# A GRU step's recurrent product in three parts instead of two

**Trace summary.** The page is one execution under the profiler, slowest core; times in us unless marked ns, Lnnn a source line. Parts: engine busy times, 40 slices in busy tenths (PEclk is TensorE's granted clock), DMA queues, the critical chain, the costliest instruction groups (busy, mean ns, idle before and its releaser), DMA issues.

```text
span 483.7 us, 18726 instructions; the slowest of 8 cores (473.2 to 483.7 us)
## 1 busy us (share of the span) xinstructions
PE 355.6 (74%) x8412; PEld 271.5 (56%) x8412; DVE 237.0 (49%) x991; ACT 150.8 (31%) x602; POOL 28.7 (6%) x42
## 2 busy tenths in 40 slices
PE   3055999777799999888887666666666666666664
PEld 2012434433679899787576555555555555555553
DVE  3464443654433334331455655555555555555554
ACT  1002235366323223412232332333323323323332
POOL 8200000000011001120000000000000000000000
PEclk9555557979999999998899999999999999999998
DMA  2423619996000000000000000000000000000000
GB/s 69 118 80 91 210 57 281 332 283 193 1 1 1 2 1 1 1 1 0 3 5 4 3 4 5 4 4 4 4 4 5 4 3 4 5 3 4 5 4 24
DMA packets 12294, 22.12 MB, mean 46 GB/s; under 512 B 2450, under 2 KB 9590, under 8 KB 11958
## 3 DMA queue, kind: packets, MB, share of 16 engines
q1 hardware_dynamic: 11904, 20.82, 14.0%
q10 hardware_dynamic: 310, 0.10, 0.1%
HBM read 19.43 MB, written 1.44 MB: 43 GB/s over the span
## 4 chain that ended last, share of the span: by engine, by line
DVE 19%; PE 19%; ACT 11%; issue 3%; DVEq 0%
PE ps L1739 18%; DVE work L1824 7%; ACT work L1788 5%; ACT work L1790 5%; DVE work L1833 5%; DVE work L1825 5%; DVE work L1827 2%; PE ps L1730 1%; PE ps L1779 0%; DVE gi L1809 0%; DVE work L1840 0%; PE ps L1736 0%; DVEq L1723 0%; DVE ps L1819 0%
## 5 line engine op out<-in xcount | busy, mean ns | idle before, releaser
L1739 PE MATMUL ps<-w_hh,work 128*2 128x128 f32 (+1 forms) x4096 | 108.0, 246 | 72.8 <-DVE work L1833 72.8
L1739 PEld LDWEIGHTS ps<-w_hh,work 128*2 128x2 f32 x4096 | 82.6, 85 | 98.1 <-DVE work L1833 96.5
L1739 PE MATMUL ps<-gi,ident 128*2 128x64 f32 (+1 forms) x3072 | 80.3, 237 | 0.8 <-DVE ps L1819 0.8
L1786 ACT ACTIVATE work<-work 128x4 f32<-128x4 f32 x128 | 26.5, 207 | 163.5 <-DVE work L1824 163.5
L1824 DVE STREAM_TRANSPOSE work<-ps 128x64 f32<-128x64 f32 x128 | 32.3, 252 | 68.2 <-PE ps L1739 68.0
L1739 PEld LDWEIGHTS ps<-gi,ident 128*2 128x2 f32 x3072 | 62.0, 85 | 2.4 <-DVE ps L1819 1.2
L1833 DVE TENSOR_TENSOR_SCAN work<-work 128x12 f32<-128x12 f32 x128 | 23.4, 183 | 35.2 <-ACT work L1790 35.2
L1822 DVE STREAM_TRANSPOSE work<-ps 128x64 f32<-128x64 f32 x128 | 35.9, 280 | 0.7 <-PE ps L1739 0.7
L1825 DVE STREAM_TRANSPOSE work<-ps 128x64 f32<-128x64 f32 x128 | 33.6, 262 | 0.0
L904 DVE TENSOR_REDUCE cols<-ps 128x2 f32<-128x512 f32 x32 | 21.2, 688 | 24.5 <-PE ps L401 24.0
L401 PE MATMUL ps<-ring 75*128 75x256 bf16 x64 | 18.5, 413 | 18.5 <-DMA ring<-k_scratch 17.2
(11 more groups left out here) (188 smaller groups left out, 417.1 us busy)
## 6 DMA issues: line engine op xcount, KB each, us to landing
big<-in_L_cond_qkv_w SPq DMA_DIRECT2D x1, 6144.0 KB, 24.4
ring<-in_L_cond_out_w SPq DMA_DIRECT2D x1, 2048.0 KB, 29.3
ring<-in_L_cond_ffn_w SPq DMA_DIRECT2D x2, 1024.0 KB, 23.0
cond_w<-in_L_cond_ada_w SPq DMA_DIRECT2D x1, 1536.0 KB, 6.9
ring<-q_scratch SPq DMA_DIRECT2D x4, 288.0 KB
ring<-k_scratch SPq DMA_DIRECT2D x4, 288.0 KB
k_scratch<-work SPq DMA_DIRECT2D x4, 192.0 KB, 6.3
w_qkv<-in_L_cond_W_qkv SPq DMA_DIRECT2D x1, 768.0 KB, 7.6
```

The source lines that it names most:

```text
L1739: return nc.tensor.matmul(m.ps[SLAB * j:SLAB * j + B, g + t % 2, 0:w.free_size()], state, w, tile_position=(0, SLAB * j), skip_group_check ...
L1786: nc.scalar.activation(rz.rearrange("p (c s) -> p c s", s=2)[:, :, 1], r_cols[:, 0:COLS], ACT.Sigmoid).then_inc(pair_s, 1)
```

**Old kernel.**

| what | us |
| --- | --- |
| median of 3 runs (lowest, highest) | 486.89 (485.93, 487.45) |
| span of the profiled execution, core 1, the slowest | 483.7 |
| spans of all cores | 473.2 to 483.7 |
| PE busy | 355.6 |
| VectorE busy | 237.0 |
| ScalarE busy | 150.8 |

**Task.**

```python
def cell(h, x):
    gi = x @ W_ih + b_ih
    gh = h @ W_hh + b_hh
    i_r, i_z, i_n = jnp.split(gi, 3, axis=-1)
    h_r, h_z, h_n = jnp.split(gh, 3, axis=-1)
    r = jax.nn.sigmoid(i_r + h_r)
    z = jax.nn.sigmoid(i_z + h_z)
    n = jnp.tanh(i_n + r * h_n)
    h_new = (1.0 - z) * n + z * h
    return (h_new, h_new)
xs = jnp.swapaxes(inputs, 0, 1)
_, hs = jax.lax.scan(cell, initial_state, xs)
```

**Modification.**

`RH` is split into `R` and `HID`, each with 64 columns, a pair of banks and a semaphore. The groups of `gates` come in the order reset, candidate, update. The candidate's input share moves from banks of its own into the second 64 columns of the update gate's banks, so its injection and the update gate's become one group of 128 columns, and the update group of `gates` waits until that share has been transposed out. VectorE's order of transposes stays.

```diff
--- before.py
+++ after.py
@@ -1699,23 +1699,23 @@
     z3 = w.take(3 * COLS)
     npre = w.take(2 * COLS)
     res = w.take(B * D)
-    names = ("gru_bias gru_gi_ps gru_later_ps gru_gi gru_zeroed gru_first gru_injected gru_rn_ps gru_z_ps gru_ni_turned "
+    names = ("gru_bias gru_gi_ps gru_later_ps gru_gi gru_zeroed gru_first gru_injected gru_r_ps gru_h_ps gru_z_ps gru_ni_turned "
              "gru_r_turned gru_z_turned gru_r_and_hidden gru_n_and_z gru_npre gru_state gru_back_ps gru_summed gru_stored").split()
-    (bias_s, gi_ps, later_ps, gi_s, zeroed, set_s, injected, rn_ps, z_ps, ni_turned,
+    (bias_s, gi_ps, later_ps, gi_s, zeroed, set_s, injected, r_ps, h_ps, z_ps, ni_turned,
      r_turned, z_turned, pair_s, nz_s, npre_s, state_s, back_ps, summed, stored) = [sem(x) for x in names]
 
-    RH, Z, NI, GI, LATER = 0, 2, 4, 4, 6
+    R, HID, Z, GI, LATER = 0, 2, 4, 4, 6
     GATES = ((0, 2 * D), (2 * D, 3 * D))
     PIECES = 3 * D // P
     piece = lambda i: m.ps[:, LATER + i // 4, i % 4 * P:(i % 4 + 1) * P]
     bank = lambda g, t: m.ps[:, g + t % 2, 0:UNITS]
-    hidden = lambda t: m.ps[:, RH + t % 2, UNITS:2 * UNITS]
+    added = lambda t: m.ps[:, Z + t % 2, UNITS:2 * UNITS]
 
     spread = lambda v: v.rearrange("p (c k) -> p k c", k=KT)
     half = lambda s: halves.rearrange("p (c k s) -> p k c s", k=KT, s=2)[:, :, :, s]
 
     w_quads = m.w_hh[:].rearrange("p k (g j f) -> p k j g f", g=3, j=QUADS)
-    w_rh, w_z = w_quads[:, :, :, 0:3:2], w_quads[:, :, :, 1]
+    w_r, w_z, w_h = w_quads[:, :, :, 0], w_quads[:, :, :, 1], w_quads[:, :, :, 2]
 
     triples = lambda t: states[:, STRIDE * (t + 1):STRIDE * (t + 1) + 3 * COLS]
     triple = lambda t: triples(t).rearrange("p (c s) -> p c s", s=3)
@@ -1746,16 +1746,18 @@
                     pe.wait_ge(gi_s, 2 if h == 0 else 2 + PIECES)
                 if t >= 2:
                     pe.wait_ge(z_turned, t - 1)
-                for g, f in ((RH, slice(0, 2)), (Z, 2), (NI, 3)):
+                for g, f in ((R, 0), (HID, 1), (Z, slice(2, 4))):
                     for j in range(QUADS):
-                        mm = product(g, t, j, m.ident[:, at::STEPS], gi[:, h, j, f], start=True, stop=(g == NI))
+                        mm = product(g, t, j, m.ident[:, at::STEPS], gi[:, h, j, f], start=True, stop=False)
                 mm.then_inc(injected, 1)
 
             def gates(t):
                 if t > 0:
                     pe.wait_ge(state_s, t)
                 state = triple(t).rearrange("p (b k) s -> p k b s", k=KT)
-                for g, w_g, done in ((RH, w_rh, rn_ps), (Z, w_z, z_ps)):
+                for g, w_g, done in ((R, w_r, r_ps), (HID, w_h, h_ps), (Z, w_z, z_ps)):
+                    if g == Z:
+                        pe.wait_ge(ni_turned, t + 1)
                     for k in range(KT):
                         for j in range(QUADS):
                             mm = product(g, t, j, state[:, k, :, 1], w_g[:, k, j], start=False, stop=(k == KT - 1))
@@ -1776,7 +1778,7 @@
             every = states.rearrange("p (t s) -> p t s", s=STRIDE)
             for b in range(B):
                 for k in range(KT):
-                    mm = nc.tensor.transpose(m.ps[:, RH + b, k * P:(k + 1) * P], every[:, 2:N + 2, 3 * (KT * b + k) + 1], m.ident[:])
+                    mm = nc.tensor.transpose(m.ps[:, R + b, k * P:(k + 1) * P], every[:, 2:N + 2, 3 * (KT * b + k) + 1], m.ident[:])
                 mm.then_inc(back_ps, 1)
 
         @block.scalar
@@ -1801,7 +1803,7 @@
             v.memset(z3.rearrange("p (c s) -> p c s", s=3)[:, :, 1], -1.0)
             v.tensor_copy(triple(0)[:, :, 1], m.h0[:].rearrange("p b k -> p (b k)")).then_inc(set_s, 1)
 
-            v.memset(m.ps[:, 0:NI, 0:2 * UNITS], 0.0)
+            v.memset(m.ps[:, 0:Z, 0:UNITS], 0.0)
 
             gated = lambda t: t.rearrange("p (g j f) -> p g j f", j=QUADS, f=UNITS)
             for c, ((lo, hi), slots) in enumerate(zip(GATES, (slice(0, 3, 2), slice(3, 4)))):
@@ -1816,13 +1818,14 @@
                 v.tensor_tensor(gi[:, 1, i % 2 * 2:i % 2 * 2 + 2, (0, 2, 3)[i // 2]], piece(i).rearrange("p (j f) -> p j f", f=UNITS),
                                 m.gi_bias[:, 0, i * P:(i + 1) * P].rearrange("p (j f) -> p j f", f=UNITS), ALU.add).then_inc(gi_s, 1)
 
-            v.memset(m.ps[:, NI:NI + 2, 0:UNITS], 0.0).then_inc(zeroed, 1)
+            v.memset(m.ps[:, Z:Z + 2, 0:2 * UNITS], 0.0).then_inc(zeroed, 1)
             for t in range(N):
                 dve.wait_ge(injected, t + 1)
-                v.transpose(half(1), bank(NI, t)).then_inc(ni_turned, 1)
-                dve.wait_ge(rn_ps, t + 1)
-                v.transpose(spread(r_cols), bank(RH, t)).then_inc(r_turned, 1)
-                v.transpose(half(0), hidden(t)).then_inc(pair_s, 1)
+                v.transpose(half(1), added(t)).then_inc(ni_turned, 1)
+                dve.wait_ge(r_ps, t + 1)
+                v.transpose(spread(r_cols), bank(R, t)).then_inc(r_turned, 1)
+                dve.wait_ge(h_ps, t + 1)
+                v.transpose(half(0), bank(HID, t)).then_inc(pair_s, 1)
                 dve.wait_ge(z_ps, t + 1)
                 v.transpose(spread(z_cols), bank(Z, t)).then_inc(z_turned, 1)
                 dve.wait_ge(pair_s, 2 * (t + 1))
@@ -1838,7 +1841,7 @@
                 dve.wait_ge(back_ps, b + 1)
                 order = "p (j k u) -> p k j u"
                 v.tensor_tensor(res[:, b * D:(b + 1) * D].rearrange(order, j=QUADS, k=KT),
-                                m.ps[:, RH + b, 0:D].rearrange("p (k j u) -> p k j u", k=KT, j=QUADS),
+                                m.ps[:, R + b, 0:D].rearrange("p (k j u) -> p k j u", k=KT, j=QUADS),
                                 m.X[:, b].rearrange(order, j=QUADS, k=KT), ALU.add).then_inc(summed, 1)
 
         @block.sync
```

**Estimate beforehand.** It took the closed chain of 128 steps as the bound, with PE's wide reset and candidate passes holding back the transposes. Saving 0.12 us a step, 127 x 0.12 = 15 us, gave 486.9 - 15 = 472 us, range 466 to 480.

**After the run.** Slower: a run takes 4.9% more time than it did.

The change made the kernel slower: 510.99 us (508.27 to 512.17) against 487.17 us, a ratio of 1.049 with a 95% interval of 1.0441 to 1.054. That is 23.8 us more, where 15 us less had been forecast.

A forecast was written before the change was run, and what follows sets the result against it.

The forecast's parts named there:

- the work of PE stays the same: Recurrent product on TensorE (PE): three narrow groups instead of two groups were to leave its work unchanged.
- Passes of 64 columns start about 13 ns apart: Recurrent product: narrow passes start about 13 ns apart, from 32 passes of a step in 0.84 us.
- Reset ready 0.25 us sooner, update transpose bound by TensorE: Each step: reset ready at 0.42 us, update at 0.84; update transpose, bound by PE, at 0.87 instead of 0.99.
- What follows the update transpose is unchanged: End of each step: tanh, state scan and next step simply move 0.12 us forward with the update transpose.
- 0.12 us saved in each step: Recurrence: each step 0.12 us shorter, counted 127 times, 15 us in all.
- The new wait costs little: PE's wait on the injected candidate's transpose: that ends at 383.29, before the third group would start at 383.15 + 0.42.
- The strongest way to the other side: Recurrent product: narrow passes no closer than about 20 ns, each step 0.2 us longer, about 512 us; slower 0.07.

The follow-up runs named there:

- a filler: Kernel before with one unneeded matmul of 256 columns added in each step after the injection; 488.81 us, ratio 1.003.
- the one-column fillers: Kernel before with eight unneeded matmuls of one column added in each step after the injection; 506.35 us, ratio 1.041.
- the eight narrow fillers: Kernel before with eight unneeded matmuls of 64 columns added in each step after the injection; 512.62 us, ratio 1.055.
- sixteen narrow fillers: Kernel before with sixteen unneeded matmuls of 64 columns added in each step after the injection; 563.3 us in one execution.

**Why the prediction was wrong.**

**The main cause.** TensorE ran out of instructions. The change cut the recurrent product into narrower matmuls and raised its count from 112 to 144 instructions in a step. They come in blocks of 256, and no kernel here got a block more often than every 3.6 to 3.8 us on average, while steps of 1.78 us would use one up in 3.16 us. So the average step became 2.08 us instead of 1.78. The change with 32 instructions a step taken out again (the input's share of the reset gate and the hidden product left out), and all else of it kept, took 470.9 us against 511.0 us with them; the kernel before with 32 more, of which each did next to nothing (one column), took 506.4 us against 486.2. The rate at which TensorE can work instructions off isn't the limit: in a step without a stall the 96 loads and passes of the recurrent product run through in 0.85 us, under 9 ns each, against 3.7 us / 256 = 14.5 ns in the supply. The time is lost in holes, 53 of them on the slowest core, and each of these ends 1.29 to 1.56 us after an instruction packet has arrived.

**The step that failed.** The prediction said that with three narrow groups "the work of PE stays the same", and weighed that work in columns streamed. By columns it was so. By instructions it grew by 29%, and the sum had no term for where instructions come from. That term measured 511.0 - 470.9 = 40 us, against a gain of 16 us.

**Passes of 64 columns start about 13 ns apart.** Right. 48 of them in 0.85 us, the last 219 ns long, start (0.85 - 0.219) / 47 = 13.4 ns apart, at a granted clock of 1.00 (the level of 2.4 GHz) in this stretch. In the trace four passes, one for each column quarter, start 5 to 9 ns after one another, and the next pass for the same quarter comes 56 ns after the last (109 ns with 128 columns, 216 with the 256 of a filler). So passes for different column quarters overlap. The Trainium skill says this in TensorEngine Tiling (Array Packing), Key Properties: different tiles can load weights and multiply in parallel; the trace agrees.

**Reset ready 0.25 us sooner, update transpose bound by TensorE.** Right but for one handoff. In a step without a stall the last passes of the three groups end 0.41, 0.63 and 0.85 us after the first matmul starts; 0.42, 0.63 and 0.84 were forecast. Each transpose starts 0.07 us after that, at 0.47, 0.70 and 0.92 us; 0.44, 0.65 and 0.87 were forecast, with 0.02 to 0.03 us for the handoff. Before, the reset transpose too had started 0.067 us after its last pass (0.620 and 0.687 us), the update transpose 0.15 us after its own, behind two others on VectorE. So the update transpose moved forward by 0.07 us and not by 0.12.

**What follows the update transpose is unchanged.** Wrong. The prediction read the tanh as waiting for the update sigmoid to finish. The kernel before, from 1.0 to 1.2 us after the first matmul of a step (381.25): the reset sigmoid, the scan that forms the tanh's argument, the update sigmoid.

```profile
382.22 0.21 ACT L1786 ACTIVATE work<-work 128x4 f32<-128x4 f32 x1 [1.25 <-DVE work L1824]
...
382.46 0.17 DVE L1830 TENSOR_TENSOR_SCAN work<-work 128x8 f32<-128x8 f32 x1
382.48 0.21 ACT L1788 ACTIVATE work<-work 128x4 f32<-128x4 f32 x1
```

The tanh (382.67) starts 0.02 us before the update sigmoid ends, and 0.03 us after the end of that scan, which itself starts 0.03 us after the end of the reset sigmoid, in every step. A transpose and its sigmoid are 0.03 us apart too. So the reset gate's path set the time of the tanh: reset transpose, reset sigmoid, scan. With the reset gate earlier this path has time to spare: the tanh now starts 0.09 us after the end of the scan, and 0.11 us after the start of the update sigmoid (0.19 before). From update transpose to tanh it is 0.39 us, where it had been 0.43. This is read from the distances in the traces; no run tests it.

**0.12 us saved in each step.** Right in size for each step that has its instructions, 1.90 to 1.78 us, but in part by luck. The update transpose gave 0.07 us, and the shorter way from there to the tanh, which the prediction took as unchanged, 0.03 to 0.04; the tanh itself is 0.02 us shorter. The tanh starts at 1.31 us, 1.30 was forecast. Without the stalls the kernel took 470.9 us, and 472 was the forecast for the whole change.

**The new wait costs little.** This is TensorE's wait for the transpose of the candidate's input share, ahead of the update group. Right: in a step without a stall all 48 passes run through in 0.85 us.

**The strongest way to the other side.** The prediction named 512 us for it, and 511 came. That is chance: its mechanism, narrow passes 20 ns apart, was wrong: the loss isn't 0.2 us in every step. 55 of 127 steps are faster than before, and 53 stalls, 0.82 us on average, fall on the others, in part in time in which TensorE was idle anyway.

**What the profile before would have told.** Its instruction queue brought 42 packets in 180 us, one in 4.3 us, and the shortest distance between two in the recurrence was 3.44 us. The step forecast, 1.78 us with 144 instructions, needed one in 3.16 us, faster than any two had come. That alone proved no limit, since the kernel before asked for no more, but it was the term to ask about.

**What to carry to other kernels.**

Count the instructions of the engine beside its columns, above all in a long unrolled loop of small matmuls, where each f32 matmul of the source is two loads and two passes. Divide the instructions by the time forecast for the loop, and compare with how often packets of the instruction queue come in the kernel at hand: here 256 instructions in about 3.7 us, or 14.5 ns each, was the most over many steps. A saving in latency that is bought with more instructions is worth having only while it stays under that rate; the same split with 112 instructions a step gained 16 us, though that kernel leaves out the input's share of two parts and computes something else.

**What the runs showed of the hardware.**

Instruction supply bounded TensorE in four kernels, at 3.68, 3.70, 3.77 and 3.64 us for 256 instructions (mean step x 256 / instructions a step, for the one-column fillers, the change, the eight and the sixteen narrow fillers). Single packets came as close as 3.21 us, with the eight narrow fillers. The packets themselves take 0.9 to 1.4 us. In the kernel after, work resumes 1.29 to 1.56 us after a packet's end, and the next packet begins 1.01 to 1.62 us after that. Packet, resumption and next packet follow one another there, and the three add up to 3.2 to 4.6 us, where the packets come 3.35 to 4.50 us apart; what passes inside the two waits is not shown.

The Trainium skill, in Runtime: NRT & Kernel Launch, section Instruction fetch mechanics, says that instructions are refilled in blocks of 16 KiB, 256 of them, by a DMA queue that the sequencer drives. The trace agrees: packets of 16 KB, and 15 more of them for 4,096 more instructions. The section also says that the fetch is hidden, since dispatch is slower than the refill. Here the measurement decides against that: 53 stalls on one core, and 40 us.

The stalls are not the result of other traffic of the same core: from 300 to 480 us its DMA moves 5 GB/s, and of 54 packets 48 are those of the instruction queue. Whether the fetches of the other seven cores lengthen them wasn't tried.
